# Score matmuls of two tiles cut into 32-row groups that write four PSUM banks

## What was changed

The 24 score matmuls of a tile (8 head pairs x 3 products) no longer run over 128 rows each but over the 32 rows that hold the two heads: four row groups in turn, each writing its own bank, and each bank now holds pairs i and i + 4 instead of 2i and 2i + 1. All four biases come first. The places of the pairs in `pT` follow. In TensorE's list, values, gate and hidden work of tiles 0 and 1 change places; in ScalarE's list the normalization of x1 and its split come ahead of the exponentials and of the weight copy; in VectorE's list the two attended halves of tile 0 stand between the maxima of tile 1.

```diff
--- before.py
+++ after.py
@@ -506,7 +506,8 @@
                     sT_full.wait(act, a, i)
                     if i == 0:
                         pv_full.wait(act, a - 2)
-                    act.activation(pT[:, a % 2, 2 * i:2 * i + 2, :], pairs_of(fb[i] if a < PARTS else sc[i % 2]), ACT.Exp,
+                    held = slice(i, NP, PT) if a < PARTS else slice(2 * i, 2 * i + 2)
+                    act.activation(pT[:, a % 2, held, :], pairs_of(fb[i] if a < PARTS else sc[i % 2]), ACT.Exp,
                                    scale=SCALE).then_inc(pT_done.sem, 1)
 
             def split_x1(a):
@@ -546,12 +547,12 @@
             gate_weight_high()
             lowrank_weight()
             first_rows(1)
+            normalize_x1(0, 0)
+            normalize_x1(0, 1)
+            probabilities(1, 0)
+            split_x1(0)
+            probabilities(1, 1, 2, 3)
             wo_high(0)
-            normalize_x1(0, 0)
-            probabilities(1, 0)
-            normalize_x1(0, 1)
-            probabilities(1, 1, 2, 3)
-            split_x1(0)
             split_queries(2)
             wo_high(1)
             lowrank_rows(0)
@@ -675,31 +676,32 @@
                 pe.matmul(out[:, :], both[:, :, :].rearrange("p a k -> p (a k)"), bT[:, cols(u)].unsqueeze(1).to_broadcast([P, 2, T]),
                           start=True, stop=False)
 
-            def first_scores(u, *pairs):
-                for i in pairs:
-                    if i == 0:
-                        ql_done.wait(pe, u)
+            def first_bias(u, *banks):
+                for i in banks:
                     if u > 0 or i >= KT:
                         smax_done.wait(pe, u, i)
                     add_bias(fb[i], u)
-                    if u == 0 and i % 2 == 0:
-                        pe.wait_ge(kml_done, 1 + i // 2)
-                    for j in (2 * i, 2 * i + 1):
-                        g, heads = j // PT, slice(2 * (j % PT), 2 * (j % PT) + 2)
-                        out = fb[i][:, j % 2 * T:(j % 2 + 1) * T]
-                        k_hi, k_lo = (k[:, 0, g, heads, :].rearrange("p h k -> p (h k)") for k in (km, kml))
-                        pe.matmul(out, k_hi, qh[:, g, :], start=False, stop=False)
-                        pe.matmul(out, k_hi, ql[:, g, :], start=False, stop=False)
-                        pe.matmul(out, k_lo, qh[:, g, :], start=False, stop=False)
+
+            def first_scores(u):
+                ql_done.wait(pe, u)
+                for g in range(KT):
+                    if u == 0:
+                        pe.wait_ge(kml_done, g + 1)
+                    for keys, rows in ((km, qh), (km, ql), (kml, qh)):
+                        for r in range(PT):
+                            part = slice(r * PR, (r + 1) * PR)
+                            pe.matmul(fb[r][:, g * T:(g + 1) * T], keys[part, 0, g, 2 * r:2 * r + 2, :].rearrange("p h k -> p (h k)"),
+                                      rows[part, g, :], start=False, stop=False)
 
             def first_maxima(u, *banks):
                 for i in banks:
                     if i == 0:
                         mT_done.wait(pe, u)
                         pe.wait_ge(one_hot, 2)
-                    for j in (2 * i, 2 * i + 1):
-                        last = pe.matmul(fb[i][:, j % 2 * T:(j % 2 + 1) * T], hot[:, 2 * j:2 * j + 2, :].rearrange("p h k -> p (h k)"),
-                                         mr[:, u, :], start=False, stop=j % 2 == 1)
+                    for g in range(KT):
+                        j = g * PT + i
+                        last = pe.matmul(fb[i][:, g * T:(g + 1) * T], hot[:, 2 * j:2 * j + 2, :].rearrange("p h k -> p (h k)"),
+                                         mr[:, u, :], start=False, stop=g == KT - 1)
                     last.then_inc(sT_full.sem, 1)
 
             def scores(a, *banks):
@@ -731,7 +733,7 @@
                         x1_done.wait(pe, a - 1, t)
                     if t == 0:
                         pT_done.wait(pe, a, i)
-                    for j in (2 * i, 2 * i + 1):
+                    for j in (i, i + PT):
                         v = vv[:, 0, j, :, :].rearrange("p h v -> p (h v)")
                         last = pe.matmul(sc[t][:, j * 2 * VW:(j + 1) * 2 * VW], pT[:, a % 2, j, t * P:(t + 1) * P], v, start=True, stop=True)
                     if i == NQ - 1:
@@ -842,35 +844,32 @@
             queries(0, 0, 1)
             batch_values()
             scores_for_max(0, 0, 1, 2, 3)
-            first_scores(0, 0, 1)
+            first_bias(0, 0, 1, 2, 3)
             turn_max(0)
-            first_scores(0, 2)
-            first_maxima(0, 0, 1)
+            first_scores(0)
             turn_x(1)
-            first_scores(0, 3)
-            first_maxima(0, 2, 3)
+            first_maxima(0, 0, 1, 2, 3)
             queries(1, 0, 1)
             first_values(0, 0, 0, 1, 2, 3)
+            first_values(0, 1, 0, 1, 2, 3)
             scores_for_max(1, 0, 1)
             turn_x(2)
             scores_for_max(1, 2, 3)
-            first_values(0, 1, 0, 1, 2, 3)
-            first_scores(1, 0, 1)
+            first_bias(1, 0, 1, 2, 3)
             turn_max(1)
-            first_scores(1, 2, 3)
+            first_scores(1)
             first_maxima(1, 0, 1, 2, 3)
-            first_values(1, 0, 0, 1)
             turn_x1(0)
-            queries(2, 0)
-            first_values(1, 0, 2, 3)
-            queries(2, 1)
-            first_values(1, 1, 0, 1)
+            queries(2, 0, 1)
             gate(0, 0)
             gate(0, 1)
-            for i in range(0, FT, 2):
-                hidden_base(0, i)
+            hidden_base(0, 0)
+            hidden_base(0, 2)
+            first_values(1, 0, 0, 1, 2, 3)
             turn_lowrank(0)
-            first_values(1, 1, 2, 3)
+            hidden_base(0, 4)
+            hidden_base(0, 6)
+            first_values(1, 1, 0, 1, 2, 3)
             first_hidden(0)
             scores_for_max(2, 0)
             first_hidden(1)
@@ -1108,11 +1107,12 @@
             split_x(1)
             split_queries(1)
             mask_bias(later_cols)
-            maxima(1, 0, 1)
+            first_attended(0)
+            maxima(1, 0)
+            first_attended(1)
+            maxima(1, 1)
             split_x(2)
             maxima(1, 2, 3)
-            first_attended(0)
-            first_attended(1)
             bias_low(1, later_cols)
             split_x1(0)
             split_queries(2)
```

## What the kernel has to compute

```python
q, k, v = heads(layernorm(x) @ Wq.T + bq), heads(ctx @ Wk.T + bk), heads(ctx @ Wv.T + bv)
probs = softmax(q * scale @ k.T + (1 - mask) * -10000)          # over 64 keys
x = x + tanh(g_xattn) * merge(probs @ v)
n = layernorm(x)
e = argmax(n @ gate_W.T + gate_b)                               # 8 experts, top 1
h = relu(n @ wi_W.T + wi_b + (n @ lora_A[e].T) @ lora_B[e].T)   # 1024 wide
x = x + tanh(g_ffn) * (h @ wo_W.T + wo_b)
```

## Baseline

| what | value |
|---|---|
| time, median of 3 runs | 120.18 us (119.81 to 120.36) |
| the profiled execution's own time | 120.83 us |
| its span on the slowest core | 119.1 us |
| TensorE busy | 111.1 us, 93% of the span |
| VectorE, ScalarE, GpSimd busy | 62.3, 53.1, 40.7 us |
| TensorE busy from 15.00 to 22.50 us | 7.50 us |
| from 22.50 to 30.00 | 7.48 us |
| from 30.00 to 37.00 | 6.21 us |
| from 37.00 to 46.00 | 8.62 us |
| from 46.00 to 60.00 | 13.75 us |
| from 60.00 to 80.00 | 20.00 us |

### Its profile

The page is one execution under the profiler, slowest core; times in us unless marked ns, Lnnn a source line. Parts: engine busy times, 40 slices in busy tenths (PEclk is TensorE's granted clock), DMA queues, the critical chain, the costliest instruction groups (busy, mean ns, idle before and its releaser), DMA issues.

```text
span 119.1 us, 2199 instructions; the slowest of 8 cores (117.3 to 119.1 us)
## 1 busy us (share of the span) xinstructions
PE 111.1 (93%) x827; PEld 103.8 (87%) x827; DVE 62.3 (52%) x181; ACT 53.1 (45%) x98; POOL 40.7 (34%) x80
## 2 busy tenths in 40 slices
PE   4958999999997999999999999999999998999991
PEld 3737879999987988889899999899999998899990
DVE  3318385249941397986813088766223915823311
ACT  7636285987187503473943222547522252024200
POOL 6524939219779990623500003500000152000000
PEclk9996799999999999999999999999999999999999
DMA  3999978200021144200100024411010000110011
GB/s 92 172 287 362 229 156 240 116 0 3 11 55 40 37 97 102 66 0 6 44 0 0 6 55 100 110 43 44 0 50 0 0 0 24 29 44 0 0 44 44
DMA packets 5964, 8.06 MB, mean 68 GB/s; under 512 B 1055, under 2 KB 4512, under 8 KB 5826
## 3 DMA queue, kind: packets, MB, share of 16 engines
q1 hardware_dynamic: 5954, 7.93, 25.0%
HBM read 4.91 MB, written 1.05 MB: 50 GB/s over the span
## 4 chain that ended last, share of the span: by engine, by line
PE 64%; DVE 15%; ACT 6%; DMA 6%; issue 3%; POOL 2%; SPq 1%; ACTq 0%; POOLq 0%; DVEq 0%
DMA bt<-maskT 6%; PE fb L823 5%; PE fb L796 5%; PE fb L825 5%; PE fb L824 5%; PE fb L797 5%; PE fb L798 5%; PE sc L747 4%; PE sc L736 3%; PE fb L805 3%; PE mx L632 2%; PE sc L657 2%; PE sc L659 2%; DVE sc L1010 2%; PE mx L633 2%
## 5 line engine op out<-in xcount | busy, mean ns | idle before, releaser
L1075 DVE SCALAR_TENSOR_TENSOR hl<-fb,hh 128x512 fp32r<-128x512 f32 x16 | 11.0, 686 | 16.2 <-ACT hh L523 16.2
L823 PE MATMUL fb<-wo,hh 128*128 128x256 f32 x64 | 18.7, 292 | 0.4 <-DVE hl L1075 0.4
L523 ACT ACTIVATE hh<-fb 128x512 fp32r<-128x512 f32 x16 | 9.5, 596 | 20.6 <-PE fb L805 20.6
L796 PE MATMUL fb<-x1h,wi 128*128 128x256 f32 x64 | 18.5, 288 | 0.0
L825 PE MATMUL fb<-wo,hl 128*128 128x256 f32 x64 | 18.0, 281 | 0.0
L824 PE MATMUL fb<-wo,hh 128*128 128x256 f32 x64 | 18.0, 281 | 0.0
L797 PE MATMUL fb<-x1l,wi 128*128 128x256 f32 x64 | 18.0, 281 | 0.0
L798 PE MATMUL fb<-x1h,wi 128*128 128x256 f32 x64 | 17.9, 280 | 0.0
L343 POOL TENSOR_TENSOR ve<-mv,eps 128x2 f32<-128x2 f32 x3 | 0.6, 200 | 36.5 <-DVE mv L1038 36.5
L823 PEld LDWEIGHTS fb<-wo,hh 128*128 128x128 f32 x64 | 12.0, 188 | 0.8 <-DVE hl L1075 0.6
L824 PEld LDWEIGHTS fb<-wo,hh 128*128 128x128 f32 x64 | 12.1, 189 | 0.1
(11 more groups left out here) (146 smaller groups left out, 272.1 us busy)
## 6 DMA issues: line engine op xcount, KB each, us to landing
xt<-x SPq DMA_DIRECT2D x4, 256.0 KB, 8.5
wi_raw<-wiT SPq DMA_DIRECT2D x2, 512.0 KB, 8.7
wo_raw<-woT SPq DMA_DIRECT2D x1, 1024.0 KB, 14.8
qs<-qh SPq DMA_DIRECT2D x16, 64.0 KB, 2.0
y<-x SPq DMA_DIRECT2D x8, 128.0 KB, 1.7
qs<-ql SPq DMA_DIRECT2D x8, 64.0 KB, 2.0
lb_raw<-lowT SPq DMA_DIRECT2D x1, 392.0 KB
kb_raw<-kbundle SPq DMA_DIRECT2D x1, 384.0 KB, 6.9
```

Of the source, the lines that this page charges most:

```text
L523: act.activation(hh[:, 2 * i:2 * i + 2, :], pairs_of(fb[i]), ACT.Relu).then_inc(hh_done.sem, 1)
L796: pe.matmul(out, wi[:, 0, k, c], x1h[:, f % 2, k, :], start=k == 0, stop=False)
L823: pe.matmul(o, hh[:, i, c], wo[:, i, 0, :], start=i == 0, stop=False)
L1075: dve.scalar_tensor_tensor(hl[:, 2 * i:2 * i + 2, :], pairs_of(fb[i]), 0.0, hh[:, 2 * i:2 * i + 2, :].bitcast(F32), ALU.max, ALU.subtract) ...
```

## Expected

TensorE's instruction stream was taken to set the end unless made to wait; tile 0 gives nothing and tile 1 comes 1.0 us later, so 120.2 + 1.0 = 121.2 us, range 118.2 to 124.6 us.

## On the chip

The edit cost 6.7% of the run time.

The changed kernel took 127.69 us (126.89 to 128.66), against 120.18 us before: a ratio of 1.067, 95% interval 1.056 to 1.078. The prediction was 121.2 us with a range from 118.2 to 124.6 us.

A forecast was written before the change was run, and what follows sets the result against it.

The forecast's parts named there:

- The saving: Score matmuls on TensorE: the 24 of a tile take some 0.75 us instead of about 2.8, 4.1 us less in all.
- The rival that weight loads of different row groups follow one another: Score matmuls: loads in sequence, nothing of 4.1 us saved, both chains grow about 1.8; near 124.8 us; one in four.
- Tile 0 gives nothing: Tile 0: fourth bias waits for the maxima, first exponential at 20.5 us against 20.53, so the time saved becomes a wait.
- Tile 1 comes 1.0 us later: Tile 1: VectorE does attended halves ahead of later maxima, so the maxima's matmuls start at 34.9 us instead of 33.92.
- the case for 118.2 us: Score stages: loads overlap and VectorE's halves fill its waits, so half of the 4.1 us is kept; about 118.2 us.
- 120.2 + 1.0 = 121.2 us: Closing sum: kernel before plus tile 1's 1.0 us delay, which stays because TensorE has no slack from 37 us on.

## Review

### Why the prediction was wrong

**The cause of the loss.** The change frees TensorE time in a stage where other engines decide when the next work may start. The freed time became waits, and after them the chip granted TensorE half its clock, for about 3 us on one core and 7 and 10 us on the slowest one of the profiled execution, while the engine was busy again. With matmuls of no use put into those waits, and nothing else changed, the kernel took 122.37 us instead of 127.69 (1.013 and 1.067 of the kernel before). So some 5% of the 6.7% is the clock; about 1.3% is left at full clock, and comes with the new order of the work.

**The saving (held).** The prediction put the 24 matmuls of a tile at 0.75 us instead of 2.8, if four row groups run together. They did: all four matmuls of a group started together, and groups 0.12 us apart, against 0.47 us in a kernel with the new order and 128-row matmuls, and the 24 took 0.91 us. The rival that weight loads of different row groups follow one another at 0.12 us each, which would have cost the saving, is refuted. (Its price was added up too low: 2.8 us instead of 0.75 is 2.05 us more a tile, not 1.8, and the time would have been 125.3 us.) The Trainium skill (TensorE: Matmul & The Clock Gate, section "The mechanism") says that a weight load overlaps with matmuls under way if its row group differs, and the trace agrees: four matmuls with their loads took the 0.12 us of one.

**Tile 0 gives nothing (held, a little worse).** The fourth bias waits for VectorE's maxima, and the first exponential was forecast to stay in place. On the slowest core it came 2.55 us after the maxima instead of 2.16, and TensorE then waited 1.2 us for the split of x.

**Tile 1 comes 1.0 us later (held, mis-sized).** VectorE takes the attended halves (the normalized outputs of tile 0's attention) between the maxima of tile 1, and so delays three biases. With the waits filled and the clock full, the matmuls that add tile 1's maxima started 1.1 us later than before on the same core, and its span was 118.7 us instead of 117.4: 1.3 us. The kernel before, and the filled one:

```profile
32.19 1.09 PE L701 MATMUL fb<-mr,hot 128*128 128x256 f32 x8
...
33.32 1.21 PE L703 MATMUL fb<-mr,hot 128*128 128x256 f32 x8
```

So VectorE's work did not come earlier than laid out, as the case for 118.2 us had it. The 32-row matmuls alone, in the order of before and with filling, left the time where it was (121.13 against 120.94 us, ratio 1.002, interval 0.998 to 1.006), and without filling one core that kept full clock took 117.8 us: the chain from VectorE's statistics through GpSimd to the normalized x1 and the exponentials sets the pace there, not TensorE.

**The step that failed.** The sum ended with "120.2 + 1.0 = 121.2 us". It put what the waits do to the clock at nothing, and took every matmul after the waits at the pace of the kernel before. The prediction had itself counted the tile 0 saving as a wait and implied some 3 us of waiting in tile 1 (2.05 freed and the next step 1.0 later), but gave waiting no price beyond its own length. On the core that set the time the clock was 0.50 from 32 to 38 us and 0.51 from 45 to 55 us, with matmuls 0.21 us apart instead of 0.12. That core took 125.1 us, the ones that kept the clock 118.8 to 119.4 us. The missing term was 5.7 us on the slowest core, more than all others together, and filling the waits took 5.3 us off the time. The range ended at 124.6 us for another reason (loads in sequence, 124.8 us), which did not happen.

**What came before the falls.** The kernel before also waits, 0.7 us and 0.4 us in this stage, and kept full clock there on all eight cores of the profiled execution. In 3 of 24 others it too had a core with a mean of 0.958 or 0.972, and no trace shows where. The changed one waits 1.2, then 1.1 and 0.7 close together, then 1.2 to 1.4 again. Six of its eight cores had these same waits in the same execution and kept the clock, so the waits make a fall likely and do not force it. The Trainium skill (TensorE: Matmul & The Clock Gate, section "Why this matters for your kernels") advises to leave no long idle gaps between bursts of matmuls. The trace agrees in kind, and shows falls after short gaps as well: on the slowest core the clock fell after waits of 1.2 us at most. Nor are waits the whole story. In the changed kernel with VectorE's list of before and with filling, no wait over 0.3 us was left between 14 and 60 us, and yet the clock of three cores fell, near the end of 32 value matmuls of 34 columns in a row, with TensorE busy. The new order puts these 32 together, where the kernel before has 16 and 16. Whether that run brings the clock down was not tried, and stays open. Row groups are not needed for a fall: with the new order and 128-row matmuls the clock fell on all cores (128.67 us).

**Which list costs the 1.3 us at full clock.** Not VectorE's: with that list alone put back the kernel took 130.83 us, and 125.24 us filled, with full-clock cores at 120.4 to 120.9 us. With the new orders of TensorE and ScalarE, the new one of VectorE is the better one. What either of these two costs alone was not tried.

### What to carry to other kernels

Before making a stage of TensorE shorter, find what releases the work behind it; if that doesn't move, the saving becomes idle time, and on eight cores it can cost more than its own length through the clock of the slowest core: here the slowest core waited some 3 us more than before in these stages (4.2 for 1.1 us), and filling the waits was worth 5.3 us. A cheap test: put matmuls of no use, to a free bank, where TensorE would wait. If the time falls, the clock is the loss; if it then equals that of the old kernel, the saving was never on the path. A mean clock below 1 on single cores, changing from execution to execution, is the sign to look for; then look in which stretch it fell, as the kernel before has cores at 0.985 too, from a fall ahead of 15 us.

### What was not expected

- The lower clock can last far longer than the wait ahead of it. In the kernel with the 32-row matmuls alone, waits of 0.94 and 1.54 us were followed by 10 to 14 us at half clock on all eight cores; with VectorE's list put back, three cores stayed there for some 20 us. TensorE was busy for nearly all of that time.
- The same instruction lists lost the clock on no, one or both occasions from core to core: in one execution of the changed kernel six cores kept it throughout, one lost it once in these stages and one twice. The time is that of the slowest of eight such outcomes: in all four executions at least one core had a mean of 0.932 or less.
- A kernel with 3.7 us of added useless matmuls (16 of them, at 0.23 us) was 4% faster than without.
